# Moving one output product by a step and alternating two PSUM banks near the end of an attention stage

## The chip, the cores and the metric

The kernel runs on the 8 cores of one Trainium2 chip. Each core computes 2 of the 16 sequences of the batch and all cores run the same program on their own data. The time is that of the slowest core, in microseconds of device time.

## What is computed

```python
x = x + L0_xattn(layernorm(x), ctx)      # first cross attention
x = x + L0_ffn(layernorm(x))             # selected small update, 8 experts
x = x + L1_xattn(layernorm(x), ctx)      # second cross attention: the stage of this change
x = x + L1_ffn(layernorm(x))             # gated feed forward with low-rank experts

def L1_xattn(x, ctx):                    # x: 16 x 112 x 512, ctx: 16 x 375 x 256
    q = rmsnorm((x @ Wq).reshape(..., 16, 128), gq)      # 16 heads of 128
    k = rmsnorm((ctx @ Wk).reshape(..., 16, 128), gk)
    v = (ctx @ Wv).reshape(..., 16, 128)
    attn = softmax(q @ k.T / sqrt(128))
    return (attn @ v).reshape(..., 2048) @ Wo
```

## The kernel before

The function `phase_select_and_attention1` computes the second line's update and then the second attention. The attention's work on a core is cut into 8 **turns**: a turn is a group of 4 heads of one of the core's 2 sequences (`G = 4`, `B = 2`, `TURNS = 8`), so there are 32 heads to do (`HEADS = 32`), numbered through. Each turn also needs 4 **units**: three products of 125 context tokens with a group's part of Wk and one product of the 112 tokens with Wq. A unit is projected into a PSUM bank (`unit`), its squares are summed on ScalarE (`square`), GpSimd raises the mean to the power -1/2 (`a_root`), VectorE scales it (`scale`, written to `a_kn`), TensorE transposes it (`unit_T`, into the bank `a_t`), and ScalarE and VectorE take it out of the bank as a high and a low half (`unit_hi`, `unit_lo`: `a_keysT_hi`, `a_keysT_lo`, for a Wq unit `a_qT_hi`, `a_qT_lo`). Every product is made of three matmuls of such halves (high x high, high x low, low x high).

For a head n the order is: `score(n)` into the banks `a_s`, its maximum on VectorE (`max_`, `a_nmax`), the exponentials on ScalarE (`exp`), the normalisation on VectorE (`normalise`), the transposition of the probabilities on TensorE (`pt(n)`, 3 transposes), and their high and low half (`probs_hi` on ScalarE, `probs_lo` on VectorE: `a_probsT_hi`, `a_probsT_lo`). For turn i: `mix(i)`, the product of 4 heads' probabilities with the context (into the two banks `a_m`), its copies (`mix0` on VectorE and `mix1` on ScalarE, both named `a_mixT`), `head_values(i)`, the product with Wv, its halves (`heads_hi`, `heads_lo`: `a_oT_hi`, `a_oT_lo`), the output product `out(i)` with Wo (12 matmuls of 512 columns), and `x_out(i)` on VectorE, which adds it to `x_all`.

The order of the work is written out by hand. Each engine has a loop over steps n = -1 to 30 with its own list of calls, and semaphores join the engines. On TensorE step n is: `score(n + 1)`, `unit_T(n + 6)`, `pt(n - 1)`, `unit(n + 8)`, and then, by n modulo 4, `mix` (1), `head_values` (2) or `out` (3) of the turn before, n // 4 - 1. On VectorE it is `max_(n + 1)`, `normalise(n)`, `scale(n + 7)`, `unit_lo(n + 6)`, `probs_lo(n - 1)`, and then `mix0` (1), `heads_lo` (2) or `x_out` (3). Units end at 31: step 23 is the last with a projection, step 25 the last with a unit's transposes. The last turn's heads start at `TAIL` = 28, and from step 27 on the scores run two heads ahead.

Three rules of this order matter here. An engine works through its list in order, so an instruction that waits holds all behind it. `pt(n)` writes one bank, `a_pt`, up to head 27, and so waits until `probs_lo(n - 1)` has read it; from 28 on it alternates with the bank `a_t`, which the units' transposes no longer need. And the second half of `mix(i)` writes the bank of `out(i - 1)`, and waits for `x_out(i - 1)`.

Of the kernel before, what the change touches and what calls it, by code (L numbers as in the profile page):

```python
# [15 lines left out]
B, S, D, C = 16 // CORES, 112, 512, 256  # L16
# [7 lines left out]
G = 4  # L24
# [939 lines left out]
def phase_select_and_attention1(nc, A, pre, ident, neg_half, x_all):  # L964
# [16 lines left out]
    HEADS, UNITS = TURNS * G, TURNS * G  # L981
# [9 lines left out]
    WARM, WARM_END = 10, 5  # L991
    STEPS = range(-1, HEADS - 1)
    TAIL = HEADS - G
    PAIR = G // 2

    with ExitStack() as ctx:
# [36 lines left out]
        proj, tbank = [bank("proj0"), bank("proj1")], bank("t")  # L1033
        sbank, ptbank = [bank("s0"), bank("s1")], bank("pt")
# [13 lines left out]
        t_hi, t_out = sem("t_hi"), sem("t_out")  # L1048
# [13 lines left out]
            return (proj + mbank)[m % 4] if m < LEAD else proj[m % 2]  # L1062

        def pt_bank(n):
            return ptbank if n < TAIL or n % 2 else tbank

        def score_bank(n):
            return sbank[n % 2] if n < TAIL or n >= TAIL + 2 else proj[n % 2]

        def last_mix_bank(k, c):  # L1070
            return (sbank if k else proj)[c]
# [2 lines left out]
            return mbank[1 if i < TURNS - 1 else 0]  # L1074

        def last_heads_bank(k):
            return ptbank if k else tbank

        def unit_tbank(m):
            return ptbank if m < FIRST_Q and m % 2 else tbank  # L1080
# [102 lines left out]
        def _(act):  # L1183
# [10 lines left out]
            def unit_hi(m):  # L1194

                i, t = order[m]
                act.wait_ge(trs, bank_use(m) + 1)
                if i >= 2:
                    act.wait_ge(scores, (i - 1) * G)
                if t == KT:  # L1200
                    out, src = qT[0][:, i % 2, :, :], unit_tbank(m)[:, 0:G * S].rearrange("p (h s) -> p h s", h=G)
                    act.activation(out.bitcast(FP32R), src, ACT.Copy, scale=g_col[:, :]).then_inc(t_hi, 1)
                else:
                    out, src = keysT[0][:, i % 2, :, t * KR:(t + 1) * KR], unit_tbank(m)[:, 0:G * KR].rearrange("p (h s) -> p h s", h=G)
                    act.activation(out.bitcast(FP32R), src, ACT.Copy).then_inc(t_hi, 1)  # L1205

            def exp(n):

                act.wait_ge(maxes, n + 1)
                if n >= 4:  # L1210
                    act.wait_ge(pts, n - 3)
                act.activation(probs[:, n % 4, :], score_bank(n)[0:S, 0:KV], ACT.Exp, bias=nmax[:, n % 4:n % 4 + 1],  # L1212
                               accum_out=sums[:, n % 4:n % 4 + 1]).then_inc(exps, 1)
# [10 lines left out]
            def mix1(i):  # L1224

                act.wait_ge(mixes, CT * i + 2)
                act.activation(mixT[:, 1, :], mbank[1][:, 0:G * S], ACT.Copy).then_inc(mix1_out, 1)

            def last_mix1(k):

                half = slice(k * PAIR * S, (k + 1) * PAIR * S)
                act.wait_ge(mixes, CT * (TURNS - 1 + k) + 2)
                act.activation(mixT[:, 1, half], last_mix_bank(k, 1)[:, 0:PAIR * S], ACT.Copy).then_inc(mix1_out, 1)

            def last_heads_hi(k):

                act.wait_ge(heads_out, TURNS + k)
                act.activation(oT[0][:, k * PAIR:(k + 1) * PAIR, :].bitcast(FP32R), last_heads_bank(k)[:, 0:PAIR * S].rearrange("p (h s) -> p h s", h=PAIR),
                               ACT.Copy).then_inc(o_hi, 1)

            def heads_hi(i):

                act.wait_ge(heads_out, i + 1)
                act.activation(oT[0][:, :, :].bitcast(FP32R), mbank[0][:, 0:G * S].rearrange("p (h s) -> p h s", h=G), ACT.Copy).then_inc(o_hi, 1)
# [60 lines left out]
            for n in STEPS:  # L1305
                if n >= 1 and n + LEAD - 2 < UNITS:
                    unit_hi(n + LEAD - 2)
                ahead = n + 1 if n < TAIL - 1 else n + 2
                if 0 <= n - 1 < HEADS and n % G != 1:
                    probs_hi(n - 1)  # L1310
                if 0 <= ahead < HEADS:
                    exp(ahead)
                if n == TAIL + 1:
                    mix1(n // G - 1)
                if 0 <= n - 1 < HEADS and n % G == 1:
                    probs_hi(n - 1)
                if n >= 5 and n % G == 1 and n != TAIL + 1:
                    mix1(n // G - 1)
                if n >= 6 and n % G == 2:
                    heads_hi(n // G - 1)  # L1320
                if n == TAIL - 2:
                    exp(TAIL)
# [21 lines left out]
        def _(dve):  # L1344
# [58 lines left out]
            def x_out(i):  # L1403

                dve.wait_ge(wos, i + 1)
                dve.tensor_tensor(x_all[:, i % B, :], out_bank(i)[0:S, :], x_all[:, i % B, :], ALU.add).then_inc(x_done, 1)

            def last_mix0(k):

                dve.wait_ge(mixes, CT * (TURNS - 1 + k) + 1)  # L1410
                dve.tensor_copy(mixT[:, 0, k * PAIR * S:(k + 1) * PAIR * S], last_mix_bank(k, 0)[:, 0:PAIR * S]).then_inc(mix0_out, 1)

            def last_heads_lo(k):

                heads = slice(k * PAIR, (k + 1) * PAIR)
                dve.wait_ge(o_hi, TURNS + k)
                dve.tensor_tensor(oT[1][:, heads, :].bitcast(FP32R), last_heads_bank(k)[:, 0:PAIR * S].rearrange("p (h s) -> p h s", h=PAIR),
                                  oT[0][:, heads, :], ALU.subtract).then_inc(o_out, 1)
# [103 lines left out]
            for n in STEPS:  # L1522
                ahead = n + 1 if n < TAIL - 1 else n + 2
                if 0 <= ahead < HEADS:
                    max_(ahead)
                if n == 0:
                    scale(FIRST_Q + 1)
                if 0 <= n < HEADS - 1:
                    normalise(n)
                if n >= 1 and n + LEAD - 1 < UNITS:  # L1530
                    scale(n + LEAD - 1)
                if n >= 1 and n + LEAD - 2 < UNITS:
                    unit_lo(n + LEAD - 2)
                if n == TAIL + 1:
                    wo_low(dve, NG - 1, 0)
                    mix0(n // G - 1)
                if 0 <= n - 1 < HEADS - 1:
                    probs_lo(n - 1)
                if n >= 5 and n % G == 1 and n != TAIL + 1:
                    mix0(n // G - 1)  # L1540
                if n == HEADS - 2:
                    normalise(n + 1)
                if n >= 6 and n % G == 2:
                    heads_lo(n // G - 1)
                if n == TAIL - 2:
                    max_(TAIL)
                if n >= 7 and n % G == 3:
                    x_out(n // G - 1)
                for g in range(NG):
                    if g >= 2 and n == first_use(g) - 2:  # L1550
                        slot_lo(wk, wk_rows, (wk_hi, g - 1), g, slice(0, CT), wk_split)
                    if g >= 2 and n - wq_at(g) in (1, 2):
                        slot_lo(wq, wq_rows, (wq_hi, 2 * (g - 2) + n - wq_at(g)), g, half_of(DT, n - wq_at(g) - 1), wq_split)
                    if g < NG - 1 and n - g * B * G in (5, 6):
                        wo_low(dve, g, n - g * B * G - 5)
# [11 lines left out]
        def _(pe):  # L1567
# [50 lines left out]
            def pt(n):  # L1618

                pe.wait_ge(pnorms, n + 1)  # L1620
                if 0 < n < TAIL:
                    pe.wait_ge(pt_out, n)
                if n > TAIL:
                    pe.wait_ge(pt_out, n - 1)
                for t in range(KT):
                    ins = pe.transpose(pt_bank(n)[0:KR, t * S:(t + 1) * S], probs[:, n % 4, t * KR:(t + 1) * KR], ident[0:S, 0:S])  # L1626
                ins.then_inc(pts, 1)
# [57 lines left out]
            def out(i):  # L1685

                g = i // B
                pe.wait_ge(o_out, i + 1)
                if i % B == 0:
                    pe.wait_ge(wo_split, 2 * g + 2)  # L1690
                product(mbank[1][0:S, :], [([o[:, j, :] for o in oT], [w[:, j, :] for w in wo]) for j in range(G)]).then_inc(wos, 1)
# [67 lines left out]
            for n in STEPS:  # L1759
                ahead = n + 1 if n < TAIL - 1 else n + 2  # L1760
                if 0 <= ahead < HEADS:
                    score(ahead)
                if n in (2, 3):
                    keep_warm(pe, mbank[1], ident, 4)
                if n >= 1 and n + LEAD - 2 < UNITS:
                    unit_T(n + LEAD - 2)
                if 0 <= n - 1 < HEADS - 1:
                    pt(n - 1)
                if n >= 1 and n + LEAD < UNITS:
                    unit(n + LEAD)  # L1770
                if n >= 5 and n % G == 1:
                    mix(n // G - 1)
                if n >= 6 and n % G == 2:
                    head_values(n // G - 1)
                if n == TAIL - 2:
                    score(TAIL)
                if n >= 7 and n % G == 3:
                    out(n // G - 1)
            pt(HEADS - 2)
            pt(HEADS - 1)  # L1780
            last_mix(0)
# [513 lines left out]
```

## Time and profile before

| | |
|---|---|
| median of 3 runs | 371.3 us (370.85 to 372.35) |
| the profiled execution | 371.04 us |
| its span (first to last instruction, slowest core, core 6) | 369.3 us |
| spans of the eight cores | 367.0 to 369.3 us |
| TensorE (PE) busy | 351.5 us, 95% |
| VectorE, ScalarE, GpSimd busy | 237.9, 195.9, 135.5 us |
| granted TensorE clock | 1.000 on seven cores, 0.999 on one |

The profile is one execution, seen on its slowest core. Times in it count from the span's first instruction. What the runs take beyond the span, 371.04 - 369.3 = 1.7 us, lies around it. TensorE's matmuls are pipelined: the durations of its rows overlap, and what counts for its pace is the distance from one start to the next. The second attention's steps run from about 140 us to 298.5 us, where the block of experts (`f_` names) begins.

### The profile page before, as it was taken

How to read it: one execution, taken by the hardware profiler on the slowest of the kernel's cores; microseconds unless marked ns; L12 is line 12 of the kernel's file. 1: busy time of each engine (PE TensorE's matmuls, PEld its weight loads, DVE VectorE, ACT ScalarE, POOL GpSimd, SP SyncE). 2: the span in 40 equal slices, each digit the busy share in tenths (PEclk: the TensorE clock that was granted, in tenths of full speed). 3: DMA queues.
4: the chain of work that ended last, by engine and by line, in shares of the span. 5: the costliest groups of instructions: out<-in, count | busy, mean ns of one | idle time of the engine just before them, and what ended most of it. 6: DMA issues, size and time to landing. Idle time of an engine off the chain costs nothing. (4 is left out here: it accounts for less than half of the span.)

```text
span 369.3 us, 6296 instructions; the slowest of 8 cores (367.0 to 369.3 us)
## 1 busy us (share of the span) xinstructions
PE 351.5 (95%) x2233; PEld 277.4 (75%) x2233; DVE 237.9 (64%) x525; ACT 195.9 (53%) x639; POOL 135.5 (37%) x170
## 2 busy tenths in 40 slices
PE   8999999998999988989999999999899999999996
PEld 3635556676577767878888878888778889999974
DVE  5565656467547876659776696659567266997600
ACT  2255446866236757658666665558346253675300
POOL 2034485999125463314455473313102022500000
PEclk9999999999999999999999999999999999999999
DMA  7999930000000008200920030100339836000000
GB/s 171 316 238 293 212 60 2 3 0 2 2 1 3 0 2 240 101 2 9 249 87 2 0 114 2 58 0 8 108 99 299 273 97 211 2 0 3 2 24 25
DMA packets 16773, 30.62 MB, mean 83 GB/s; under 512 B 4531, under 2 KB 5171, under 8 KB 16742
## 3 DMA queue, kind: packets, MB, share of 16 engines
q1 hardware_dynamic: 16308, 30.04, 28.6%
q8 instruction: 18, 0.29, 0.3%
q10 hardware_dynamic: 434, 0.18, 0.3%
q14 instruction: 13, 0.11, 0.1%
HBM read 29.75 MB, written 0.46 MB: 82 GB/s over the span
## 5 line engine op out<-in xcount | busy, mean ns | idle before, releaser
L1149 POOL TENSOR_TENSOR a_msq<-a_msq,a_eps 125x4 f32<-125x4 f32 (+1 forms) x32 | 12.0, 376 | 80.5 <-ACT a_squares L1190 80.5
L1151 POOL TENSOR_TENSOR a_root<-a_msq,neg_half 125x4 f32<-125x4 f32 (+1 forms) x32 | 34.7, 1084 | 2.5
L1190 ACT ACTIVATE a_squares<-a_proj 125x128 bf16<-125x128 f32 (+1 forms) x112 | 29.5, 288 | 9.1 <-PE a_proj L1572 9.1
L1389 DVE TENSOR_TENSOR a_probsT_lo<-a_pt,a_probsT_hi 125x336 fp32r<-125x336 f32 x30 | 15.0, 500 | 18.8 <-ACT a_probsT_hi L1221 18.7
L1221 ACT ACTIVATE a_probsT_hi<-a_pt 125x336 fp32r<-125x336 f32 x30 | 14.1, 470 | 23.1 <-PE a_m L1572 20.3
L1358 DVE TENSOR_TENSOR a_kn<-a_proj,a_root 125x512 f32<-125x512 f32 (+1 forms) x28 | 19.3, 688 | 8.7 <-POOL a_root L1151 8.4
L1190 ACT ACTIVATION_READ_ACCUMULATOR a_squares<-a_proj 125x1 f32 (+1 forms) x112 | 24.4, 220 | 0.0
L1212 ACT ACTIVATE a_probs<-a_s,a_nmax 112x375 f32<-112x375 f32 x30 | 17.7, 589 | 5.6 <-DVE a_nmax L1377 5.6
L1205 ACT ACTIVATE a_keysT_hi<-a_t 128x500 fp32r<-128x500 f32 x21 | 12.9, 614 | 12.3 <-PE a_t L1602 12.3
L1602 PE MATMUL a_t<-ident,a_kn 125*128 125x125 f32 (+1 forms) x116 | 17.2, 270 | 2.3 <-DVE a_keysT_lo L1371 2.1
L1572 PE MATMUL a_proj<-pre_kq_wk_hi,a_ctxT_hi 128*125 128x512 f32 x44 | 19.4, 441 | 0.0
L1626 PE MATMUL a_pt<-ident,a_probs 112*125 112x112 f32 x90 | 15.5, 282 | 2.2 <-DVE a_probsT_lo L1389 2.2
L1602 PEld LDWEIGHTS a_t<-ident,a_kn 125*128 125x128 f32 (+1 forms) x116 | 13.0, 140 | 5.9 <-DVE a_kn L1358 3.3
L1377 DVE TENSOR_REDUCE a_nmax<-a_s 112x1 f32<-112x375 f32 x30 | 16.2, 541 | 1.9 <-PE a_s L1572 1.9
L1572 PE MATMUL a_proj<-pre_kq_wk_hi,pre_kq_ctxT_lo 128*125 128x512 f32 x44 | 17.3, 394 | 0.0
L1572 PE MATMUL a_proj<-pre_kq_wk_lo,a_ctxT_hi 128*125 128x512 f32 x44 | 17.3, 394 | 0.0
L812 PEld LDWEIGHTS a_pt<-ident,a_probs 112*125 112x125 f32 x72 | 11.1, 188 | 8.3 <-ACT a_probs L411 3.3
L411 ACT ACTIVATE a_probs<-a_s,a_nmax 112x359 f32<-112x359 f32 x20 | 11.3, 566 | 9.4 <-DVE a_nmax L545 9.4
L791 PE MATMUL a_s<-a_keysT,a_qT 128*112 128x359 f32 x40 | 15.7, 479 | 0.0
L318 POOL TENSOR_TENSOR a_rstd<-a_msq,neg_half 125x16 f32<-125x16 f32 (+1 forms) x4 | 11.6, 2900 | 11.2 <-DVE a_msq L515 11.2
L1572 PE MATMUL a_m<-a_probsT_hi,a_ctx_tok_hi 125*128 125x448 f32 x42 | 15.4, 367 | 0.0
L1371 DVE TENSOR_TENSOR a_keysT_lo<-a_t,a_keysT_hi 128x500 fp32r<-128x500 f32 x21 | 14.1, 669 | 2.0 <-ACT a_keysT_hi L1205 2.0
(492 smaller groups left out, 1143.8 us busy)
## 6 DMA issues: line engine op xcount, KB each, us to landing
pre_wq_loaded<-in_L_xattn_Wq SPq DMA_DIRECT2D x4, 1024.0 KB, 11.7
a_wo_loaded<-in_L_xattn_Wo SPq DMA_DIRECT2D x4, 1024.0 KB, 8.5
pre_late_w_gate_loaded<-in_L_ffn_W_gate SPq DMA_DIRECT2D x1, 2752.0 KB, 15.1
pre_late_w_up_loaded<-in_L_ffn_W_up SPq DMA_DIRECT2D x1, 2752.0 KB, 21.6
f_w_down_loaded<-in_L_ffn_W_down SPq DMA_DIRECT2D x1, 2560.0 KB, 11.5
pre_wk_loaded<-in_L_xattn_Wk SPq DMA_DIRECT2D x4, 512.0 KB, 9.3
a_wv<-in_L_xattn_Wv SPq DMA_DIRECT2D x4, 512.0 KB, 4.1
a_wq<-in_L_xattn_Wq SPq DMA_DIRECT2D x1, 1024.0 KB, 9.9
```

The source lines that it names most:

```text
L791: pe.matmul(scores_bank(n)[0:S, 0:NM], qT[:, h, :], keysT[:, h // G, :], start=True, stop=True).then_inc(scores, 1)
L1151: pool.tensor_tensor(root[0:rows, m % 4, :], msq[0:rows, m % 4, :], neg_half[0:rows, :].broadcast_to([rows, G]), ALU.pow).then_inc(roots, 1)
L1190: ins = act.activation(squares[0:rows, m % 4, cols], unit_bank(m)[0:rows, cols], ACT.Square, scale=SCALE, accum_out=msq[0:rows, m % 4, j:j ...
L1212: act.activation(probs[:, n % 4, :], score_bank(n)[0:S, 0:KV], ACT.Exp, bias=nmax[:, n % 4:n % 4 + 1], accum_out=sums[:, n % 4:n % 4 + 1]) ...
L1221: act.activation(probsT[0][:, :, n % G, :].bitcast(FP32R), pt_bank(n)[0:KR, 0:KT * S].rearrange("p (t s) -> p t s", t=KT), ACT.Copy).then_ ...
L1358: dve.tensor_tensor(kn[0:rows, m % 2, :].rearrange("p (h d) -> p h d", h=G), unit_bank(m)[0:rows, :].rearrange("p (h d) -> p h d", h=G), r ...
L1371: dve.tensor_tensor(keysT[1][:, i % 2, :, cols].bitcast(FP32R), unit_tbank(m)[:, 0:G * KR].rearrange("p (h s) -> p h s", h=G), keysT[0][:, ...
L1377: dve.tensor_reduce(nmax[:, n % 4:n % 4 + 1], score_bank(n)[0:S, 0:KV], AXX, ALU.max, negate=True).then_inc(maxes, 1)
L1389: dve.tensor_tensor(probsT[1][:, :, n % G, :].bitcast(FP32R), pt_bank(n)[0:KR, 0:KT * S].rearrange("p (t s) -> p t s", t=KT), probsT[0][:, ...
L1572: ins = pe.matmul(out, a, b, start=k == 0, stop=k == len(parts) - 1)
L1602: ins = pe.transpose(unit_tbank(m)[:, j * rows:(j + 1) * rows], kn[0:rows, m % 2, j * P:(j + 1) * P], ident[0:rows, 0:rows])
L1626: ins = pe.transpose(pt_bank(n)[0:KR, t * S:(t + 1) * S], probs[:, n % 4, t * KR:(t + 1) * KR], ident[0:S, 0:S])
```

## The change

Two edits, both near the end of the second attention.

The output product of the fifth turn, out(4), stood at the end of step 23 (`LATE_OUT` = 28 - 4 - 1 = 23), and stands now at the end of step 24, on TensorE, and so does its addition `x_out(4)` on VectorE.

The transposed probabilities alternate between two banks from head 25 on (`PAIRED` = 28 - 4 + 1 = 25), not from 28 on: odd heads from 25 on go to `a_t`, even ones to `a_pt`. Heads from 26 on wait for the head two before, not for the one before; head 25 waits until all units' transposes have been read out of `a_t`. The two halves of the last turn's head product swap their banks, as the even heads are now in `a_pt`.

```diff
+    PAIRED = TAIL - G + 1
+    LATE_OUT = TAIL - G - 1
...
         def pt_bank(n):
-            return ptbank if n < TAIL or n % 2 else tbank
+            return tbank if n >= PAIRED and n % 2 else ptbank
...
         def last_heads_bank(k):
-            return ptbank if k else tbank
+            return tbank if k else ptbank
...
# VectorE's steps
-                if n >= 7 and n % G == 3:
+                if n >= 7 and n % G == 3 and n != LATE_OUT:
                     x_out(n // G - 1)
+                if n == LATE_OUT + 1:
+                    x_out(LATE_OUT // G - 1)
...
             def pt(n):
 
                 pe.wait_ge(pnorms, n + 1)
-                if 0 < n < TAIL:
+                if 0 < n < PAIRED:
                     pe.wait_ge(pt_out, n)
-                if n > TAIL:
+                if n == PAIRED:
+                    pe.wait_ge(t_out, UNITS + B)
+                if n > PAIRED:
                     pe.wait_ge(pt_out, n - 1)
...
# TensorE's steps
-                if n >= 7 and n % G == 3:
+                if n >= 7 and n % G == 3 and n != LATE_OUT:
                     out(n // G - 1)
+                if n == LATE_OUT + 1:
+                    out(LATE_OUT // G - 1)
```

How the instructions stand before and after, at three places. First TensorE, from the end of out(4) (`a_m<-a_wo...`) through step 24 and into step 25, before:

```order
L1572 MATMUL a_m<-a_wo_hi,a_oT_lo 112x512
L1572 MATMUL a_s<-a_keysT_hi,a_qT_hi 112x376
L1572 MATMUL a_s<-a_keysT_lo,a_qT_hi 112x376
L1572 MATMUL a_s<-a_keysT_hi,a_qT_lo 112x376
L1602 MATMUL a_t<-ident,a_kn 128x125 x4
L1626 MATMUL a_pt<-ident,a_probs 125x112 x3
L1572 MATMUL a_s<-a_keysT_hi,a_qT_hi 112x376
```

And after the change, from the end of unit 31's projection (`a_proj`) on, to the first of out(4)'s 12 matmuls:

```order
L1576 MATMUL a_proj<-pre_kq_wq_hi,a_xnT_lo 112x512
L1576 MATMUL a_s<-a_keysT_hi,a_qT_hi 112x376
L1576 MATMUL a_s<-a_keysT_lo,a_qT_hi 112x376
L1576 MATMUL a_s<-a_keysT_hi,a_qT_lo 112x376
L1606 MATMUL a_t<-ident,a_kn 128x125 x4
L1632 MATMUL a_pt<-ident,a_probs 125x112 x3
L1576 MATMUL a_m<-a_wo_hi,a_oT_hi 112x512
```

Step 24's score(25), unit_T(30) and pt(23) now stand ahead of out(4), directly behind unit 31's projection.

Then VectorE, step 24 with its neighbours, from probs_lo(22) on, before:

```order
L1389 TENSOR_TENSOR a_probsT_lo<-a_pt,a_probsT_hi 125x3x112
L1406 TENSOR_TENSOR x_all<-a_m,x_all 112x512
L1377 TENSOR_REDUCE a_nmax<-a_s 112x1
L1382 RECIPROCAL a_rsum<-a_sums 112x1
L1384 TENSOR_SCALAR a_probs<-a_probs,a_rsum 112x375
L1358 TENSOR_TENSOR a_kn<-a_proj,a_root 112x512
L1371 TENSOR_TENSOR a_keysT_lo<-a_t,a_keysT_hi 128x4x125
```

And after:

```order
L1391 TENSOR_TENSOR a_probsT_lo<-a_pt,a_probsT_hi 125x3x112
L1379 TENSOR_REDUCE a_nmax<-a_s 112x1
L1384 RECIPROCAL a_rsum<-a_sums 112x1
L1386 TENSOR_SCALAR a_probs<-a_probs,a_rsum 112x375
L1360 TENSOR_TENSOR a_kn<-a_proj,a_root 112x512
L1373 TENSOR_TENSOR a_keysT_lo<-a_t,a_keysT_hi 128x4x125
L1391 TENSOR_TENSOR a_probsT_lo<-a_pt,a_probsT_hi 125x3x112
L1408 TENSOR_TENSOR x_all<-a_m,x_all 112x512
```

x_out(4) (`x_all`) has moved behind the five instructions of step 24 and probs_lo(23).

Last TensorE in step 26: the end of score(27), pt(25) and the start of head_values(5), before:

```order
L1572 MATMUL a_s<-a_keysT_hi,a_qT_hi 112x376
L1572 MATMUL a_s<-a_keysT_lo,a_qT_hi 112x376
L1572 MATMUL a_s<-a_keysT_hi,a_qT_lo 112x376
L1626 MATMUL a_pt<-ident,a_probs 125x112 x3
L1651 MATMUL a_m<-a_mixT,a_wv 128x112 x8
```

And after:

```order
L1576 MATMUL a_s<-a_keysT_hi,a_qT_hi 112x376
L1576 MATMUL a_s<-a_keysT_lo,a_qT_hi 112x376
L1576 MATMUL a_s<-a_keysT_hi,a_qT_lo 112x376
L1632 MATMUL a_t<-ident,a_probs 125x112 x3
L1657 MATMUL a_m<-a_mixT,a_wv 128x112 x8
```

The order is the same; only the bank that pt(25) writes is another, `a_t` in place of `a_pt`.

## Rows read from the trace of the kernel before

**Rows 1.** The page, part 1: busy time, share of the span, instructions

```profile
PE 351.5 (95%) x2233; PEld 277.4 (75%) x2233; DVE 237.9 (64%) x525; ACT 195.9 (53%) x639; POOL 135.5 (37%) x170
```

**Rows 2.** Waits of TensorE, 250 to 300 us: total, times, longest

```profile
PE a_t L1602 <- DVE a_keysT_lo L1371: 1.3, 1, 1.3
PE a_pt L1626 <- DVE a_probsT_lo L1389: 1.0, 2, 0.7
PE a_t L1626 <- DVE a_probs L1384: 0.4, 1, 0.4
```

**Rows 3.** Timeline of TensorE, steps 23 to 25: start, duration, instruction, [idle before <-releaser]

```profile
257.36 0.39 PE L1572 MATMUL a_m<-a_wo_hi,a_oT_hi 128*112 128x512 f32 x1
...
260.15 0.34 PE L1572 MATMUL a_s<-a_keysT_hi,a_qT_hi 128*112 128x376 f32 x1
...
260.67 0.59 PE L1602 MATMUL a_t<-ident,a_kn 125*128 125x125 f32 x4
261.09 0.48 PE L1626 MATMUL a_pt<-ident,a_probs 112*125 112x112 f32 x3
261.34 0.41 PE L1572 MATMUL a_s<-a_keysT_hi,a_qT_hi 128*112 128x376 f32 x1
...
263.35 0.57 PE L1602 MATMUL a_t<-ident,a_kn 112*128 112x112 f32 x4 [1.25 <-DVE a_keysT_lo L1371]
263.76 0.55 PE L1626 MATMUL a_pt<-ident,a_probs 112*125 112x112 f32 x3
264.08 0.45 PE L1572 MATMUL a_m<-a_probsT_hi,a_ctx_tok_hi 125*128 125x448 f32 x1
```

**Rows 4.** Timeline of VectorE, steps 23 and 24

```profile
257.54 0.67 DVE L1371 TENSOR_TENSOR a_keysT_lo<-a_t,a_keysT_hi 128x500 fp32r<-128x500 f32 x1
258.12 0.50 DVE L1389 TENSOR_TENSOR a_probsT_lo<-a_pt,a_probsT_hi 125x336 fp32r<-125x336 f32 x1
260.35 0.69 DVE L1406 TENSOR_TENSOR x_all<-a_m,x_all 112x512 f32<-112x512 f32 x1 [1.73 <-PE a_m L1572]
260.96 0.54 DVE L1377 TENSOR_REDUCE a_nmax<-a_s 112x1 f32<-112x375 f32 x1
...
261.93 0.68 DVE L1358 TENSOR_TENSOR a_kn<-a_proj,a_root 112x512 f32<-112x512 f32 x1
262.53 0.67 DVE L1371 TENSOR_TENSOR a_keysT_lo<-a_t,a_keysT_hi 128x500 fp32r<-128x500 f32 x1
```

**Rows 5.** Timeline of GpSimd: unit 31's root

```profile
259.05 1.01 POOL L1151 TENSOR_TENSOR a_root<-a_msq,neg_half 112x4 f32<-112x4 f32 x1
```

**Rows 6.** Timeline of TensorE: head 21's transposes, and step 26

```profile
249.67 0.55 PE L1626 MATMUL a_pt<-ident,a_probs 112*125 112x112 f32 x3 [0.29 <-DVE a_probsT_lo L1389]
...
268.11 0.34 PE L1572 MATMUL a_s<-a_keysT_hi,a_qT_lo 128*112 128x376 f32 x1
269.17 0.55 PE L1626 MATMUL a_pt<-ident,a_probs 112*125 112x112 f32 x3 [0.72 <-DVE a_probsT_lo L1389]
269.61 2.04 PE L1651 MATMUL a_m<-a_mixT,a_wv 128*128 128x112 f32 x16
```

**Rows 7.** Timeline of VectorE, end of step 25

```profile
268.51 0.51 DVE L1389 TENSOR_TENSOR a_probsT_lo<-a_pt,a_probsT_hi 125x336 fp32r<-125x336 f32 x1 [3.20 <-ACT a_probsT_hi L1221]
268.94 0.61 DVE L1395 COPY a_mixT<-a_m 128x448 f32<-128x448 f32 x1
```

**Rows 8.** Timeline of VectorE and TensorE: heads_lo(5), start of out(5)

```profile
272.26 0.63 DVE L1400 TENSOR_TENSOR a_oT_lo<-a_m,a_oT_hi 128x448 fp32r<-128x448 f32 x1 [1.31 <-ACT a_oT_hi L1244]
...
272.94 0.49 PE L1572 MATMUL a_m<-a_wo_hi,a_oT_hi 128*112 128x512 f32 x1
```

**Rows 9.** Timeline of SyncE's queue, and DMA issues (KB each, us to landing)

```profile
273.33 0.51 SPq L2219 DMA_DIRECT2D pre_late_w_up_loaded<-in_L_ffn_W_up  x1
...
pre_late_w_up_loaded<-in_L_ffn_W_up SPq DMA_DIRECT2D x1, 2752.0 KB, 21.6
```

**Rows 10.** A stretch: length, busy time of each engine, clock, DMA

```profile
264.08:272.00 7.92, 7.20 (x47) 6.59 (x45) 3.56 (x9) 3.27 (x9) 0.00 (x0) 1.00 0.01 2
```

## The prediction

> **What bounds the kernel now.** I read four views of the profile, from coarse to fine. The page's first part shows TensorE busy for 95% of the span, far ahead of every other engine [rows 1]. So time is to be had only where TensorE waits, or where work is taken from it, and this change takes no work from it. The list of waits, cut to the stretch from 250 us to the end of the second attention, then says how little waiting there is: one wait of 1.3 us before the transposes of `a_kn`, two waits for `a_probsT_lo` that sum to 1.0 us with 0.7 the longest, and one of 0.4 us [rows 2]. Only after that is the timeline worth reading. I read it for TensorE from 257 us on, to name the two long waits, and then for the engine that ended each.
>
> The first wait is that of unit 31's transposes in step 25. Step 23 ends with the output product of the fifth turn, out(4), which starts at 257.36. Step 24 has no projection left (unit 32 doesn't exist), so it is only score(25), unit 30's transposes and head 23's transposes: 260.15 to 261.34. Then score(26) starts, 0.52 us of work at the pace of score(25) (260.15 to 260.67), and unit 31's transposes start only at 263.35, so TensorE loses 263.35 - 261.34 - 0.52 = 1.49 us between starts (the row's 1.25 is the same wait from the modelled end of the matmul before) [rows 3]. What ended it is `a_keysT_lo` of unit 30, which ran 262.53 to 263.20 on VectorE. It was late because VectorE's queue holds x_out(4) ahead of that whole step. x_out(4) can't start before out(4) is done, at 260.35, and the maximum of head 25, the scaling of unit 31 (261.93) and `a_keysT_lo` follow one behind another without a gap [rows 4]. The product delays the addition, and the addition delays TensorE itself two steps on.
>
> The second wait is that of head 25's transposes in step 26. The last matmul of score(27) starts at 268.11, and the transposes start at 269.17 [rows 6], because they use the bank that head 24 has to leave first, and `a_probsT_lo` of head 24 ends only at 268.51 + 0.51 = 269.02 [rows 7].
>
> **What the change does, part by part.**
>
> *out(4) and x_out(4) one step later.* No instruction is added or removed, and neither touches a DMA queue. I rebuild TensorE's row from 257.36 with the durations of [rows 3].
> - score(25) now starts at 257.36, and TensorE is ready for unit 30's transposes at 257.88. These need `a_keysT_lo` of unit 29 on VectorE, which nothing in the change moves: 257.54 to 258.21. From such an end to the start of the transposes that it releases took 263.35 - 263.20 = 0.15 us. So they start at 258.36. That is a new wait of 0.48 us (0.33 if the lag were nothing, 0.63 if it were double; I take the lag that the row shows).
> - Head 23's transposes follow 0.42 us later (260.67 to 261.09), at 258.78. They need `a_probsT_lo` of head 22, 258.12 to 258.62, plus 0.15: 258.77, just in time.
> - out(4) starts 0.32 us after them. 0.32 is what 263.76 to 264.08 took, behind transposes that had waited; without a wait it was 0.25 (261.09 to 261.34). So it starts at 259.10, takes 260.15 - 257.36 = 2.79 us, and score(26) starts at 261.89, and is through at 262.41.
> - Unit 31's transposes need unit 31 scaled and unit 30's `a_keysT_lo` written. VectorE now has nothing to wait for but `a_root`, which GpSimd ends at 259.05 + 1.01 = 260.06 [rows 5]. The scaling starts at some 260.1, `a_keysT_lo` 0.60 us later as now (261.93 to 262.53), and it ends, 0.67 us long, at 261.4. With the lag that is 261.5, some 0.9 us before TensorE gets there. **The 1.49 us are gone, whole.** To bring them back, VectorE would have to be 0.9 us later than worked out.
> - Head 24's transposes at 262.82, the mix product of the sixth turn 0.32 later: 263.14, against 264.08 now.
>
> The sum: 1.49 - 0.48 - 0.07 (the 0.32 in place of 0.25) = **0.94 us earlier**.
>
> What is late next? x_out(4) now starts 0.20 us after score(26) does (as 260.35 stands to 260.15), at 262.09, and holds VectorE for 0.61 us (to 262.70). Queued behind it are head 26's maximum, whose score ends at about that time, unit 31's low half, and then `a_probsT_lo` of head 24, which can't start before the mix product is over. The mix product takes 268.11 - 0.34 - 264.08 = 3.69 us; its second half waits for x_out(4), and reaches that wait half of this after 263.14, at 265.0. All of this is covered. Without that cover each us of it would be a us.
>
> *Two banks by turns from head 25 on.* Head 25's transposes now go to the other bank and wait for unit 31's low half, and not for head 24. That half is done at about 264.4: from head 26's maximum at 262.70 on, 0.97 us as from 260.96 to 261.93, and 0.67 of its own [rows 4]. TensorE gets to them at 267.34 (the last matmul of score(27) starts 0.94 before its 268.11, and takes a third of 0.52), so this wait of 0.7 us goes. What does it bring? What stands behind them is head_values(5), at 269.61 now, and that needs `a_mixT`, whose copy ran 268.94 to 269.55 on VectorE [rows 6, 7]. The copy stands behind head 24's `a_probsT_lo`, and both are held by the end of the mix product, not by head 25's transposes. These occupy TensorE from 269.17 to 269.49 at 0.32 us, so they were through 0.12 us before head_values(5) started. **This wait isn't on the path**: the same time is now lost one instruction later, before head_values(5), as a gap of 1.08 us (267.34 + 0.25 to 269.61 - 0.94). I cost this part at nothing. The cover is the copy. Only if it were ready earlier, by up to 1.1 us, would the part be worth up to those 0.7.
>
> The other heads whose bank changes (27 to 31) and the two last head products, whose banks are swapped, issue the same instructions. The list of waits has one more wait for a bank, of 0.3 us, and that is head 21's, at 249.67, ahead of all this [rows 2, 6]. Head 28 now has to wait for head 26's low half, which is written two steps earlier. Price of all these: nothing.
>
> *Does the 0.94 us last to the end?* Everything behind `mix(5)` is released by work that TensorE releases itself: out(5) starts at 272.94, 0.05 us after `a_oT_lo` (272.26 + 0.63 = 272.89), which stands at the end of a chain from head_values(5) [rows 8]. All of it moves along. The load of W_up is issued at 273.33, behind head_values(5), lands 21.6 us later, at 294.9 [rows 9], and is used in the block that starts at 298.5; it moves along too.
>
> The profiled execution took 371.04 us, so the sum says 371.04 - 0.94 = 370.10. The median of before lies 0.26 higher, at 371.3, and gives 370.36. I say 370.2.
>
> At one place a rule of the Trainium skill would give another time. The row shows a wait for a bank, and that it isn't on the path. "Perfetto Trace Analysis", section "Optimizing Tensor Performance" (Matmuls), has independent groups rotate through different PSUM banks, so that the evacuation of one lies beside the matmuls of the next. By that rule the 0.72 us of the second wait come back as well, and the sum would be 1.66.
>
> **The rivals.**
> - *Both waits are paid back* (0.08): the gap before head_values(5) shrinks by what head 25's transposes gain, 0.94 + 0.72 = 1.66, some 369.4 to 369.6. For it: the row with 0.7 us is TensorE's own. Against it: 269.55 and 269.61, the copy's end and the product's start.
> - *Nothing comes out* (0.10): the 0.94 us are given back later, by something that doesn't move along, or the wait before unit 30's transposes becomes as long as the one removed. 371.0 to 371.3. Against it: no wait in the list is ended by a DMA.
> - *Slower* (0.04): the gap of 1.08 us before head_values(5) lets the granted clock fall from 1.00 to the lower level (1.2 GHz in place of 2.4). The 3.3 us of work from there to out(5) (269.61 to 272.94) would take twice as long: 370.1 + 3.3 = 373.4. It decides from about 2.8 us (1.9 + 0.9) of work at half pace on. Against it: the stretch from 264 to 272 us holds waits of 0.7 us and shows 1.00 [rows 10], and so does the gap of 1.49 us. "Perfetto Trace Analysis", section "Matmul Optimizations", says that the engine scales its power with utilization and wants matmuls back to back; by that rule alone a longer gap in one piece is a risk.
>
> **How the numbers follow.** The forecast has 0.72. Its own range, from a lag of nothing to a doubled one and the two bases, is 369.9 to 370.6. Something that I don't see has 0.06, half on either side. About 0.5% (1.9 us) is what a measurement of this kernel can tell from no change; the forecast and "nothing" lie inside it. Half of the first rival and half of the unseen give faster 0.07, the last rival and the other half slower 0.07, and the rest is same, 0.86. The range takes in the first two rivals, and the 0.4 us and more by which the three runs of before differ: 369.2 to 371.6.
>
> **What would show it.** In the profile after: a wait of 0.3 to 0.5 us before unit 30's transposes, ended by `a_keysT_lo`; none before unit 31's; x_out behind the second `a_probsT_lo` on VectorE; no wait before head 25's transposes, and one of about 1 us before head_values(5), ended by `a_mixT`; mix(5) some 0.94 us earlier counted from unit 31's projection, and the same 0.94 in out(5) and at the block's end. The forecast is wrong if unit 31's transposes still wait, if head_values(5) starts less than 5.4 us after the mix product's start (5.53 now), or if the block of experts starts other than 0.9 us earlier.

## The result, and the profile after

The changed kernel is 0.22% faster: the ratio of its time to that of the kernel before is 0.9978, with a 95% interval of 0.9967 to 0.9988. Of 371.3 us that is 0.8 us (0.4 to 1.2). The medians over all 20 runs of each are 370.87 and 371.46 us; these hold runs in which one die or both ran at a lower granted clock, and the ratio leaves such runs out. The profiled execution took 370.20 us, its slowest core, core 0, spans 368.5 us. The granted clock is 1.00 in every 10 us of that core up to 360 us; its mean, 0.997, is below that of before only because of what follows its last matmul (0.71 there).

Core 0 of the changed kernel is compared here with core 6 of before [rows 3, 4, 6, 7]; unit 29's transposes, in step 23, are still untouched by the change and start at 253.79 before and at 253.83 after, so the times can be read side by side to within 0.04 us. First the waits of TensorE from 250 to 300 us (total, times, longest):

```profile
PE a_m L1657 <- DVE a_mixT L1397: 0.8, 1, 0.8
PE a_pt L1632 <- DVE a_probs L1386: 0.4, 1, 0.4
...
PE a_t L1606 <- DVE a_keysT_lo L1373: 0.3, 1, 0.3
...
PE a_pt L1632 <- DVE a_probsT_lo L1391: 0.3, 1, 0.3
```

Of the 1.3 us for `a_keysT_lo` 0.3 are left. Of the 1.0 us for `a_probsT_lo` only head 21's 0.3 are left, but a wait of 0.8 us for `a_mixT` has come, which the list of before did not have [rows 2]. TensorE's timeline from step 24 to step 26, and the block of experts:

```profile
253.83 0.62 PE L1606 MATMUL a_t<-ident,a_kn 125*128 125x125 f32 x4
...
257.40 0.33 PE L1576 MATMUL a_s<-a_keysT_hi,a_qT_hi 128*112 128x376 f32 x1
...
258.42 0.62 PE L1606 MATMUL a_t<-ident,a_kn 125*128 125x125 f32 x4 [0.34 <-DVE a_keysT_lo L1373]
258.88 0.51 PE L1632 MATMUL a_pt<-ident,a_probs 112*125 112x112 f32 x3
259.15 0.46 PE L1576 MATMUL a_m<-a_wo_hi,a_oT_hi 128*112 128x512 f32 x1
...
262.00 0.34 PE L1576 MATMUL a_s<-a_keysT_hi,a_qT_hi 128*112 128x376 f32 x1
...
262.52 0.55 PE L1606 MATMUL a_t<-ident,a_kn 112*128 112x112 f32 x4
...
263.17 0.45 PE L1576 MATMUL a_m<-a_probsT_hi,a_ctx_tok_hi 125*128 125x448 f32 x1
...
267.37 0.48 PE L1632 MATMUL a_t<-ident,a_probs 112*125 112x112 f32 x3
268.69 2.04 PE L1657 MATMUL a_m<-a_mixT,a_wv 128*128 128x112 f32 x16 [0.84 <-DVE a_mixT L1397]
...
297.70 2.47 PE L150 MATMUL f_g<-ident 128*128 128x128 f32 x20 [0.30 <-PEq L998]
```

Unit 30's transposes now wait and unit 31's don't. Head 25's transposes follow the score at once, at 267.37, and head_values(5) waits in their place. VectorE, steps 23 to 25:

```profile
257.60 0.67 DVE L1373 TENSOR_TENSOR a_keysT_lo<-a_t,a_keysT_hi 128x500 fp32r<-128x500 f32 x1
...
260.14 0.69 DVE L1360 TENSOR_TENSOR a_kn<-a_proj,a_root 112x512 f32<-112x512 f32 x1 [0.47 <-POOL a_root L1153]
260.75 0.67 DVE L1373 TENSOR_TENSOR a_keysT_lo<-a_t,a_keysT_hi 128x500 fp32r<-128x500 f32 x1
...
262.21 0.69 DVE L1408 TENSOR_TENSOR x_all<-a_m,x_all 112x512 f32<-112x512 f32 x1 [0.38 <-PE a_m L1576]
...
267.60 0.51 DVE L1391 TENSOR_TENSOR a_probsT_lo<-a_pt,a_probsT_hi 125x336 fp32r<-125x336 f32 x1 [3.13 <-ACT a_probsT_hi L1223]
268.02 0.61 DVE L1397 COPY a_mixT<-a_m 128x448 f32<-128x448 f32 x1
```

Unit 30's low half ends at 260.75 + 0.67 = 261.42, 1.1 us before TensorE asks for it. The copy `a_mixT` still stands behind head 24's low half, and ends at 268.63, 0.06 us before head_values(5).

One distance serves as the measure in all that follows: **the stretch**, from the start of unit 29's transposes to the first matmul of the block of experts. Before it is 298.63 - 253.79 = 44.84 us, after it is 297.70 - 253.83 = 43.87 us. Between the eight cores of either execution it differs by no more than 0.04 us, while their spans differ by 2.3 and 2.1 us. So it tells tenths of a microsecond that the whole time can't. Behind it nothing changes: from the first matmul of the block of experts to the end of TensorE's last, the slowest core takes 67.26 us before and 67.25 after.

### The profile page after: what moved, and what is told of

It reads as the page before. It is cut to its first block and busy times, and to the rows that moved or that the text cites. A ratio compares the mean times of both kernels' runs of the same rounds, so it can differ in the third digit from the quotient of the medians.

```text
span 368.5 us, 6297 instructions; the slowest of 8 cores (366.4 to 368.5 us)
## 1 busy us (share of the span) xinstructions
PE 351.4 (95%) x2233; PEld 277.4 (75%) x2233; DVE 237.9 (65%) x525; ACT 195.8 (53%) x639; POOL 135.4 (37%) x170
## 5 line engine op out<-in xcount | busy, mean ns | idle before, releaser
L1391 DVE TENSOR_TENSOR a_probsT_lo<-a_pt,a_probsT_hi 125x336 fp32r<-125x336 f32 x28 | 14.0, 501 | 20.8 <-ACT a_probsT_hi L1223 20.7
L1223 ACT ACTIVATE a_probsT_hi<-a_pt 125x336 fp32r<-125x336 f32 x28 | 13.2, 470 | 20.2 <-PE a_m L1576 20.2
L1632 PE MATMUL a_pt<-ident,a_probs 112*125 112x112 f32 x84 | 14.5, 281 | 1.9 <-DVE a_probsT_lo L1391 1.4
```

Source lines behind the costliest of these rows:

```text
L1391: dve.tensor_tensor(probsT[1][:, :, n % G, :].bitcast(FP32R), pt_bank(n)[0:KR, 0:KT * S].rearrange("p (t s) -> p t s", t=KT), probsT[0][:, ...
```

## The experiments

Each kernel is told by its edit, and its time by the stretch of its slowest core and, where enough runs were made, by the ratio to the kernel before.

**The move alone.** The changed kernel with the banks of before (`pt_bank`, `last_heads_bank` and the waits in `pt`):

```diff
-            return tbank if n >= PAIRED and n % 2 else ptbank
+            return ptbank if n < TAIL or n % 2 else tbank
```

> Only the fifth turn's output product and its addition stand a step later; the banks are those of the kernel before. Theory (the whole gain is this move, the bank wait of head 25's transposes is off the path): those transposes wait 0.7 us again, head_values(5) starts 5.5 us after the mix product as in both kernels, and the stretch from step 24's first score to the block of experts is as short as in the changed kernel, 140.3 us less 0.0 (within 0.05): 0.96 us shorter than before. Rival (part of the gain is the bank's): 0.1 to 0.7 us of the 0.96 are missing.

(The 140.3 us in that text is a slip for 40.3, 257.40 to 297.70.) The stretch is 298.70 - 254.84 = 43.86 us, the ratio 0.9978 (0.9959 to 0.9998). Its list of waits has head 25's 0.7 us again, and it costs nothing:

```profile
PE a_pt L1630 <- DVE a_probsT_lo L1391: 1.0, 2, 0.7
```

**The banks alone.** The kernel before, with the banks of the changed one.

> Only the banks alternate from head 25 on; the output product stays in step 23. Theory: no wait before head 25's transposes, a wait of about 1 us before head_values(5) in its place, and the block of experts starts within 0.05 us of where it starts before; the time is that of before. Rival (the bank wait was on the path): up to 0.7 us faster.

The stretch is 300.02 - 255.18 = 44.84 us, that of before to the hundredth; the ratio is 1.0009 (0.9992 to 1.0026). Here too a wait has changed its place and not its length:

```profile
269.69 0.48 PE L1630 MATMUL a_t<-ident,a_probs 112*125 112x112 f32 x3
271.01 2.04 PE L1655 MATMUL a_m<-a_mixT,a_wv 128*128 128x112 f32 x16 [0.84 <-DVE a_mixT L1397]
```

271.01 stands 15.83 us behind unit 29's transposes, and before it is 269.61 - 253.79 = 15.82. The whole gain is the move's.

**The addition alone.** The kernel before, with x_out(4) a step later on VectorE and out(4) left in step 23 on TensorE.

```diff
-                if n >= 7 and n % G == 3:
+                if n >= 7 and n % G == 3 and n != LATE_OUT:
                     x_out(n // G - 1)
+                if n == LATE_OUT + 1:
+                    x_out(LATE_OUT // G - 1)
```

> The banks of before, and out(4) stays in step 23 on TensorE; only its addition on VectorE stands a step later, behind the low half of head 23. It tells what held a_keysT_lo of unit 30. Theory of the prediction (the addition held VectorE's queue): the wait of 1.25 us before unit 31's transposes loses its 0.61 us of the addition, to about 0.6. Rival (the maximum of head 25 stands ahead as well, and its score is itself behind out(4)): VectorE can start that maximum only 0.1 us earlier, and the wait stays at 1.1 to 1.2.

The rival holds. The wait before unit 31's transposes went from 1.25 to 1.17 us, and the stretch to 44.70 us on the slowest core and 44.74 to 44.76 on the others, 0.1 us less than before. VectorE's rows show why (the last row is TensorE's):

```profile
261.04 0.55 DVE L1379 TENSOR_REDUCE a_nmax<-a_s 112x1 f32<-112x375 f32 x1 [2.23 <-PE a_s L1576]
...
262.62 0.67 DVE L1373 TENSOR_TENSOR a_keysT_lo<-a_t,a_keysT_hi 128x500 fp32r<-128x500 f32 x1
...
263.44 0.57 PE L1606 MATMUL a_t<-ident,a_kn 112*128 112x112 f32 x4 [1.17 <-DVE a_keysT_lo L1373]
```

With the addition out of the way VectorE stands idle for 2.23 us, until score(25) is done. Head 25's maximum is in the queue ahead of unit 30's low half, and its score is itself behind out(4) on TensorE. Counted from unit 29's transposes (253.98 here) the low half starts at 8.64 us, and at 8.74 before: 0.10 us earlier, where the addition had held VectorE for 0.61.

How far any other order of VectorE's list could have gone, with out(4) left in its place, no run shows. A bound can be estimated from a row of ScalarE in the kernel before, unit 30's high half, which the low half needs:

```profile
261.29 0.59 ACT L1205 ACTIVATE a_keysT_hi<-a_t 128x500 fp32r<-128x500 f32 x1 [2.60 <-PE a_t L1602]
```

It ends at 261.88, so the low half could have come at most 262.53 - 261.88 = 0.65 us earlier.

**Part of the product in the new wait.** The changed kernel, with out(4)'s first 3 matmuls behind score(25) and the other 9 where the change put them (`out_part` is a new function that issues the 3 matmuls of each head in the given range):

```diff
                 if 0 <= ahead < HEADS:
                     score(ahead)
+                if n == LATE_OUT + 1:
+                    out_part(LATE_OUT // G - 1, range(1))
...
                 if n == LATE_OUT + 1:
-                    out(LATE_OUT // G - 1)
+                    out_part(LATE_OUT // G - 1, range(1, G))
```

> The changed kernel, with the first 3 of out(4)'s 12 matmuls (0.70 us) between step 24's score and unit 30's transposes. Theory (the new wait of 0.34 us there is for a_keysT_lo of unit 29, whose time is fixed by earlier work): the 0.70 us of work fill the wait, it is gone, and the block of experts starts 0.3 us earlier than in the changed kernel. Rival (unit 31's transposes then wait again, since unit 30's transposes start 0.2 us later and the half behind them too): less than 0.1 us.

The stretch is 298.41 - 255.10 = 43.31 us, 0.56 less than in the changed kernel; the ratio is 0.9967 (0.9954 to 0.9980). The theory holds, and the gain is more than the 0.3 expected and the 0.34 of the wait's row. The rival's wait did not come: unit 31's transposes have no idle time before them. Unit 30's transposes come right behind the three matmuls:

```profile
259.19 0.39 PE L1708 MATMUL a_m<-a_wo_hi,a_oT_hi 128*112 128x512 f32 x1
...
259.88 0.59 PE L1606 MATMUL a_t<-ident,a_kn 125*128 125x125 f32 x4
260.31 0.48 PE L1632 MATMUL a_pt<-ident,a_probs 112*125 112x112 f32 x3
260.56 0.47 PE L1708 MATMUL a_m<-a_wo_hi,a_oT_hi 128*112 128x512 f32 x1
260.86 0.39 PE L1708 MATMUL a_m<-a_wo_lo,a_oT_hi 128*112 128x512 f32 x1
```

**The copies first.** The changed kernel, with `mix0(5)` and `mix1(5)` ahead of head 24's two halves in step 25. VectorE's part (ScalarE's is alike, with `mix1` and `probs_hi`):

```diff
+                if n == PAIRED:
+                    mix0(n // G - 1)
                 if 0 <= n - 1 < HEADS - 1:
                     probs_lo(n - 1)
-                if n >= 5 and n % G == 1 and n != TAIL + 1:
+                if n >= 5 and n % G == 1 and n not in (PAIRED, TAIL + 1):
                     mix0(n // G - 1)
```

> The changed kernel, with both copies of mix(5) ahead of head 24's halves on VectorE and ScalarE in step 25. It tests whether the gap of 0.84 us before head_values(5) is there for a copy that stands behind head 24's low half. Theory: VectorE's copy is done in the middle of the mix product, ScalarE's 0.6 us after its end, the gap shrinks to below 0.1, and the stretch from unit 29's transposes to the block of experts falls from 43.87 to about 42.9 us. Rival (something else releases head_values(5), or what stands behind it then waits for head 24's late halves): less than 0.3 us.

The stretch is 297.95 - 255.07 = 42.88 us, 0.99 less than in the changed kernel; the ratio is 0.9955 (0.9931 to 0.9979). VectorE copies in the middle of the mix product, ScalarE at its end, and head_values(5) has no row of a wait left (it starts 0.38 us behind head 25's transposes, 0.14 behind the end of ScalarE's copy at 268.83):

```profile
266.48 0.62 DVE L1397 COPY a_mixT<-a_m 128x448 f32<-128x448 f32 x1 [0.79 <-PE a_m L1578]
```

```profile
268.28 0.55 ACT L1229 ACTIVATE a_mixT<-a_m 128x448 f32<-128x448 f32 x1 [2.75 <-PE a_m L1578]
```

```profile
268.59 0.48 PE L1634 MATMUL a_t<-ident,a_probs 112*125 112x112 f32 x3
268.97 2.01 PE L1659 MATMUL a_m<-a_mixT,a_wv 128*128 128x112 f32 x16
```

**The copies first, with one bank.** The same with the banks of before, and so with head 25's transposes waiting for head 24's low half.

> As the run above, but with the banks of before, so that head 25's transposes still wait for head 24's low half, which now comes later. Theory (the second bank is worth something only together with the order of the copies): the stretch is 44.2 to 44.3 us, 0.3 to 0.4 longer than in the changed kernel, and 1.3 longer than the run above. Rival (the second bank is worth nothing in any order): the same as the run above.

The stretch is 299.15 - 255.06 = 44.09 us, 1.21 more than with two banks; the ratio is 0.9969 (0.9945 to 0.9994).

```profile
269.85 0.55 PE L1632 MATMUL a_pt<-ident,a_probs 112*125 112x112 f32 x3 [1.09 <-DVE a_probsT_lo L1391]
```

Four kernels with out(4) in its new place now make a square:

| stretch, us | one bank | two banks |
|---|---|---|
| head 24's halves first | 43.86 | 43.87 |
| the copies first | 44.09 | 42.88 |

The second bank is worth 0.0 us in one order and 1.2 us in the other.

**The third wait.** The changed kernel, with head 28's normalisation and head 27's low half ahead of head 30's maximum on VectorE.

```diff
+                if n == TAIL:
+                    normalise(n)
+                    probs_lo(n - 1)
                 if 0 <= ahead < HEADS:
                     max_(ahead)
...
-                if 0 <= n < HEADS - 1:
+                if 0 <= n < HEADS - 1 and n != TAIL:
                     normalise(n)
...
-                if 0 <= n - 1 < HEADS - 1:
+                if 0 <= n - 1 < HEADS - 1 and n != TAIL:
```

> The changed kernel, with head 28's normalisation and head 27's low half ahead of head 30's maximum on VectorE in step 28. It tests what stands behind the third wait in the list, 0.42 us before head 28's transposes. Theory (the maximum waits for its score and holds the normalisation): that wait goes, mix(6) then waits for head 27's low half, and the stretch falls by 0.25 to 0.35 us, to about 43.55. Rival (the wait only moves to mix(6) whole): less than 0.1.

The stretch is 299.01 - 255.44 = 43.57 us on the slowest core and 43.57 to 43.64 on all eight; by the medians of the eight cores it is 0.27 us less than in the changed kernel. The theory holds. In the changed kernel head 28's transposes start 1.16 us behind the score ahead of them, and mix(6) 0.42 us behind the transposes:

```profile
275.65 0.40 PE L1576 MATMUL a_s<-a_keysT_hi,a_qT_hi 128*112 128x376 f32 x1
...
276.81 0.58 PE L1632 MATMUL a_pt<-ident,a_probs 112*125 112x112 f32 x3 [0.42 <-DVE a_probs L1386]
277.23 0.47 PE L1576 MATMUL a_m<-a_probsT_hi,a_ctx_tok_hi 125*128 125x448 f32 x1
```

Here the first distance is 0.70 us and the second 0.61, as mix(6) waits for head 27's low half, which ends at 278.51. The 0.46 us won and the 0.19 lost make the 0.27:

```profile
278.00 0.51 DVE L1391 TENSOR_TENSOR a_probsT_lo<-a_t,a_probsT_hi 125x336 fp32r<-125x336 f32 x1
```

```profile
277.25 0.40 PE L1579 MATMUL a_s<-a_keysT_hi,a_qT_hi 128*112 128x376 f32 x1
...
277.95 0.58 PE L1635 MATMUL a_pt<-ident,a_probs 112*125 112x112 f32 x3
278.56 0.48 PE L1579 MATMUL a_m<-a_probsT_hi,a_ctx_tok_hi 125*128 125x448 f32 x1
```

**All three.** The changed kernel with three of these edits together: part of the product in the new wait, the copies first, and head 28's normalisation first.

> All three at once on the changed kernel: copies of mix(5) first, the first 3 matmuls of out(4) ahead of unit 30's transposes, head 28's normalisation first. If the three waits are independent, their gains add: 0.95 + 0.55 + 0.3 = 1.8 us off the stretch, to about 42.1 us, and with the 0.97 of the change about 2.7 us or 0.7% below the kernel before. Rival (one cover hides another, so that a wait comes back): at least 0.3 us less.

The stretch is 42.07 us on the slowest core (254.34 to 296.41), 1.80 below the changed kernel. The sum of the three gains is 0.56 + 0.99 + 0.27 = 1.82, so they add. The ratio to the kernel before is 0.9939 (0.9919 to 0.9960), 2.3 us less; this interval lies wholly below that of the changed kernel (0.9967 to 0.9988). Its list of waits for 250 to 300 us, whole:

```profile
PE a_m L1662 <- issue: 0.4, 1, 0.4
PE f_t L2010 <- DVE f_xn L144: 0.4, 1, 0.4
PE f_g L150 <- PEq L998: 0.3, 1, 0.3
PE a_pt L1637 <- DVE a_probsT_lo L1391: 0.3, 1, 0.3
```

## Why the prediction was right, and where it was not

**The sum.** 0.94 us were predicted, 0.97 came on the stretch, and 0.8 (0.4 to 1.2) in the whole time. The terms one by one: the 1.49 us before unit 31's transposes went whole. The new wait before unit 30's was put at 0.48 between starts, and is 258.42 - 257.40 - 0.52 = 0.50, with the same lag of 0.15 us behind `a_keysT_lo` (257.60 + 0.67 = 258.27). The 0.07 put on the way from the transposes to out(4) was a misread row: 0.32 was taken for what head transposes take behind a wait, but head 23's took 0.27 behind one, and before the change there are 0.32 with no wait near (179.96 to 180.28). In its place unit 30's transposes took 0.46 where 0.42 was put, head 23's 0.27 where 0.25 is the time without a wait, and out(4) 2.85 where 2.79 was put, since its first matmul now stands behind transposes and is 0.30 us ahead of the second (259.15 to 259.45), not 0.23. Against these, unit 31's transposes, head 24's and the start of mix(5), no longer behind a wait, take 0.65 us where they took 0.73 [rows 3], which the sum had left at 0.73. In order, 1.49 - 0.50 - 0.04 - 0.02 - 0.06 + 0.08 = 0.95 at the start of mix(5); the last 0.02 came between there and the block. That misses in both directions cancel to 0.01 is luck. So is it that the one profiled execution took just the 370.2 us forecast: other runs of the changed kernel took 369.93 and 371.91. The upper end of the sum's own range, 371.3 - 0.79 = 370.5, stands in the prediction as 370.6.

**The bank.** "This wait isn't on the path" holds: both kernels with one edit alone show it. By the rule on rotating PSUM banks, in the Trainium skill's "Perfetto Trace Analysis" ("Optimizing Tensor Performance", Matmuls), both waits would have come back, 1.66 us; the traces don't agree for this kernel as it stands (0.97), and do once the copies stand first, when the second bank is worth 1.21. That is the condition that the prediction named (the copy ready earlier), but its price there, "up to those 0.7", was too low: with the copies first head 24's low half comes later, and one bank waits 1.09 us for it in place of 0.72. The term was mis-sized because the other arrangement was priced with the wait of this one.

**The cause of the first wait.** This step failed: "The product delays the addition, and the addition delays TensorE itself two steps on." The rows that it rests on are true, x_out(4) stands ahead of everything and nothing idles behind it [rows 4]. But without the addition VectorE waits for score(25) all the same, and the run with the addition alone moved takes 0.1 us off, not the 0.61 that the addition holds VectorE for. What delays unit 30's low half is the product itself, by way of TensorE's own queue: score(25) and unit 30's transposes stand behind out(4), and VectorE's maximum and low half stand behind them. The move of out(4) takes both delays away at once, so the sum didn't suffer: this much of a right number rests on a cause that was read wrongly. The edit that the sentence as written invites, the addition moved alone, is worth 0.1 us, a tenth of the 0.94 of the sum.

**The rivals.** Both waits paid back: no, as told. Nothing comes out: no; the 0.94 predicted at mix(5) is 0.95 there ((264.08 - 253.79) - (263.17 - 253.83)) and 0.97 at the block. Slower by a lower clock: the gap before head_values(5) came as predicted (267.37 + 0.25 to 268.69, 1.07 us), and what stands behind it up to the block takes as long as before to within 0.01 us, so nothing behind it slowed down, and the granted clock there is 1.00. The Trainium skill's "Perfetto Trace Analysis", section "Matmul Optimizations", says that the engine scales its power with utilization and that matmuls should follow back to back; this gap of 1.07 us shows no such price here.

## What to carry to other kernels

A wait's row names the instruction that ended it, not the one that would have to go. Before an edit rests on "X holds the queue", write down when each instruction behind X could have started without it; here the next one could have started only 0.1 us earlier. And a second buffer gives nothing while the same late instruction also releases what comes next: take the order and the buffer together. Here the second bank alone was worth 0.00 us, the order alone -0.23 us, and both together 0.98 us.

## What the runs showed of the hardware

A wait costs TensorE more than its idle row. The row of unit 30's transposes shows 0.34 us, the distance between starts is 0.50 longer than the work, and filling it with work brought 0.56. Most of the rest is that the instructions behind the wait stand further apart: unit 30's transposes take 0.46 us behind the wait and 0.43 with it filled (259.88 to 260.31), head 23's 0.27 and 0.25. The weight load of unit 30's transposes starts 0.03 us ahead of them behind the wait (258.39 to 258.42) and 0.23 us ahead with it filled (259.65 to 259.88); that this is the cause isn't shown. The first 512-column matmul behind transposes is 0.30 us ahead of the second in both kernels (259.15 to 259.45, and 260.56 to 260.86 with the wait filled), so that is no cost of the wait.

The cores of one execution differ from the first 20 us on. The first attention's query projection starts between these two times on the eight cores of the profiled execution of before:

```profile
16.33 3.66 PE L743 MATMUL a_proj<-a_wq,a_xnT 128*112 128x512 f32 x8 [0.72 <-ACT a_xnT L379]
```

```profile
19.04 3.66 PE L743 MATMUL a_proj<-a_wq,a_xnT 128*112 128x512 f32 x8 [0.73 <-ACT a_xnT L379]
```

These are cores 3 and 6, the fastest and the slowest, with spans of 367.0 and 369.3 us and the same stretch near the end to 0.01 us. What makes the start differ wasn't tried. It is part of why the whole time gives the gain only as 0.4 to 1.2 us from twenty runs of each kernel, and the stretch gives it to a few hundredths from one trace of each.
